# Two gated low-rank mixtures in a two-layer decoder: head columns first, dense product behind them, one gating chain per token tile

## The chip, the cores and the metric

The kernel runs on the 8 cores of one Trainium2 chip. Each core computes one tile of 128 of the 1024 output tokens: batch element c // 2, tile c % 2. The cores don't exchange data. The two cores of a batch element both compute all 256 tokens of it up to and through the second self-attention, and one tile each afterwards. The metric is the device time of the slowest core, in microseconds.

## The reference, cut to what matters

Two layers, post-norm, in float32. Each is a self-attention, a cross-attention to 64 context rows, and a mixture of low-rank adapters beside a dense product. The mixtures are what is changed here.

```python
x = layernorm(x + L0_attn(x)); x = layernorm(x + L0_xattn(x, ctx)); x = layernorm(x + L0_ffn(x))
x = layernorm(x + L1_attn(x)); x = layernorm(x + L1_xattn(x, ctx)); x = layernorm(x + L1_ffn(x))

def L0_ffn(x):                                   # x [4, 256, 512]; E = 8 experts, rank R = 16
    result = einsum('bnd,od->bno', x, W_base) + b_base
    probs = softmax(einsum('bnd,ed->bne', x, W_gate))
    top_p, top_i = top_k(probs, 2)
    route_w = sum(one_hot(top_i, 8) * (top_p / sum(top_p))[..., None], axis=-2)
    hw = einsum('bnd,erd->bner', x, A) * route_w[..., None]
    return result + einsum('bner,eor->bno', hw, B)               # SCALING is 1

def L1_ffn(x):
    base = einsum('bsd,od->bso', x, W_base) + b_base
    adapted = softmax(xf @ W_gate.T) - (sigmoid(xf @ W_thr + b_thr) * 0.125)[:, None]
    w = adapted * (adapted >= 0)
    w = w / where(sum(w) == 0, 1, sum(w))
    return base + einsum('ner,ne,eor->no', xf @ A_w, w, B_w) * 2.0
```

## The kernel before, in words

Each engine has a program of its own, written out by hand, and the engines meet at semaphores alone: an instruction waits for a count, and within an engine everything goes in the order written. There is no scheduler. `a0`, `x0`, `f0` are self-attention, cross-attention and mixture of layer 0, `a1`, `x1`, `f1` those of layer 1. In the profile their tiles are named a_, x_ and f_; GpSimd is `pool`.

Products keep float32 accuracy by splitting each operand into a rounded high part and the remainder (low), and adding three products: high x high, high x low, low x high (`products`, line 54). The high part is a copy on ScalarE, the low part a subtraction. For the weights, streamed by SyncE in batches of 4 chunks of 128x512 through 4 raw slots and 4 split slots, the subtraction is on GpSimd (`split_low`, line 164, tile `w_low`). A raw slot takes the next batch when its subtractions are done.

Between two stages stands a norm (class `Norm`): the output addition of the stage before, the moments on VectorE, the inverse root on GpSimd (line 232), the normalisation on VectorE (line 218), four transposes on TensorE (line 239), the high part on ScalarE (line 246, `xT_high`), the low part on VectorE. `norm.products` runs the products with the high part while the low part is made (lines 258, 259, then 264).

A mixture needs 128 adapter columns (8 experts x 16), 10 gate columns (8 logits, a threshold logit, one empty) and 512 dense columns for each token. Before, these 650 columns were one row cut at 512. Batch `f0_w` or `f1_w` of the stream held adapters, gates and the first 374 dense columns, which fill one bank `AB` for each tile. The last 138 dense columns (`rraw`, split in `rh`, `rl`) went to a bank `RB`. The up projection (`uraw`, `uh`, `ul`) went to a third, `YB`. VectorE then added the three to the residual rows. f0 works on two tiles of tokens, f1 on one. The gating of f0 was done for both tiles together, so it started when both had their logits. It is a chain of short instructions on VectorE with one exponential on ScalarE between them; after it TensorE transposes the weighted adapter columns (`hw`), ScalarE and VectorE split the result (`hth`, `htl`), and TensorE multiplies it by the up matrix.

`beside` names batches of layer 1's weights that are split during f0: `a1_q0` ahead of the gating, `a1_q1` behind it.

Of the kernel before, what the change touches and what calls it, by code (L numbers as in the profile page):

```python
# [1015 lines left out]
FIRST = D - ER - GATE  # L1016
REST = D - FIRST


def mixture_inputs(ctx, nc, tag):  # L1020

    shapes = {"rraw": [P, KT, REST], "uraw": [P, D], "bias": [P, D], "first": [P, NE, NE], "thr": [P, 1]}
    return ([ctx.enter_context(nc.sbuf_tensor(f"{tag}_{n}", shape, F)) for n, shape in shapes.items()],
            ctx.enter_context(nc.semaphore(tag + "_loaded")))


def mixture_load(sp, a, tag, inputs, thresholded):
    (rraw, uraw, bias, first, thr), loaded = inputs
    for dst, src in ((rraw[:], a[tag + "_rest"]), (uraw[:], a[tag + "_up"]),
                     (bias[:], a[tag + "_bias"].partition_broadcast(P)),  # L1030
                     (thr[:], a["f1_thr"].partition_broadcast(P)) if thresholded else (first[:], a["before"])):
# [3 lines left out]
def mixture(own, k, tag, a, inputs, before, norm, rows, tiles, banks, thresholded, beside):  # L1035
# [6 lines left out]
    def sb(name, shape, dt=F):  # L1042
        return own.enter_context(nc.sbuf_tensor(f"{tag}_{name}", shape, dt))

    (rraw, uraw, bias, first, thr), loaded = inputs
    rh, rl = sb("rh", [P, KT, REST], R), sb("rl", [P, KT, REST], R)
    uh, ul = sb("uh", [P, D], R), sb("ul", [P, D], R)
    lg = sb("lg", [P, tiles, GATE])
    hw = sb("hw", [P, tiles, ER])
    hth, htl = sb("hth", [P, tiles * P], R), sb("htl", [P, tiles * P], R)  # L1050
    nmax, z, ez, th, total, over_sum, inv = (sb(n, [P, tiles]) for n in "nmax z ez th total over_sum inv".split())
    e, rank, over, wt = (sb(n, [P, tiles, NE]) for n in ("e", "rank", "over", "wt"))
    more, ties = sb("more", [P, tiles, NE, NE]), sb("ties", [P, tiles, NE, NE])
    AB, RB, HB, YB = banks
    m = semaphores(k, tag, "w_hi w_lo a_ready rest_ready lg_out shifted exp_done z_done ez_done link "
                   "hw_done ht_ready ht_hi ht_lo bias_done base_done rest_done y_ready y_done")
    w.used[weights] = (m.a_ready, tiles)
    splits = ((rraw, rh, rl), (uraw, uh, ul))

    def wide(ap):  # L1060
        return ap[:].unsqueeze(2).to_broadcast([P, tiles, NE])
# [4 lines left out]
    def gpsimd(pool):  # L1066
        norm.inverse_roots(pool)
# [3 lines left out]
        pool.wait_ge(loaded, 64)  # L1071
# [15 lines left out]

# [989 lines left out]
```

## Time and profile before

| | us |
|---|---|
| median of 3 timed runs | 555.79 (555.24 to 568.59) |
| the profiled execution | 554.44 |
| its span, slowest core (core 7) | 552.6 |
| its span, fastest core (core 3) | 546.1 |
| TensorE busy in the span | 477.2 (86%) |
| VectorE busy | 288.3 (52%) |
| ScalarE busy | 305.7 (55%) |
| GpSimd busy | 316.3 (57%) |

The span goes from the first to the last instruction of a core. The shares are averages over six stages with different limits; what the two mixtures wait for is only seen in their own stretches, which are some 25 us around 240 and the last 20.

### The profile page before, as it was taken

How to read it: one execution, taken by the hardware profiler on the slowest of the kernel's cores; microseconds unless marked ns; L12 is line 12 of the kernel's file. 1: busy time of each engine (PE TensorE's matmuls, PEld its weight loads, DVE VectorE, ACT ScalarE, POOL GpSimd, SP SyncE). 2: the span in 40 equal slices, each digit the busy share in tenths (PEclk: the TensorE clock that was granted, in tenths of full speed). 3: DMA queues.
4: the chain of work that ended last, by engine and by line, in shares of the span. 5: the costliest groups of instructions: out<-in, count | busy, mean ns of one | idle time of the engine just before them, and what ended most of it. 6: DMA issues, size and time to landing. Idle time of an engine off the chain costs nothing.

```text
span 552.6 us, 8403 instructions; the slowest of 8 cores (546.1 to 552.6 us)
## 1 busy us (share of the span) xinstructions
PE 477.2 (86%) x2910; PEld 404.5 (73%) x2910; DVE 288.3 (52%) x643; ACT 305.7 (55%) x834; POOL 316.3 (57%) x282
## 2 busy tenths in 40 slices
PE   2788786699999996757999899999878999999964
PEld 1677673277777774535999799999756999999853
DVE  2378865236555556475256764645636254454533
ACT  2599973156555555132368577677641285666730
POOL 2176754026555559174059687786862076666862
PEclk9989999799999999785999999999989999999987
DMA  7951020714444445311104234324350056444100
GB/s 197 312 154 65 14 77 9 312 59 161 157 170 158 166 163 206 116 34 49 72 1 152 94 138 153 123 107 153 103 200 2 1 168 267 177 154 154 75 0 20
DMA packets 12825, 67.59 MB, mean 122 GB/s; under 512 B 2672, under 2 KB 3184, under 8 KB 5232
## 3 DMA queue, kind: packets, MB, share of 16 engines
q1 hardware_dynamic: 12784, 67.06, 34.3%
q8 instruction: 23, 0.38, 0.2%
q14 instruction: 18, 0.15, 0.1%
HBM read 66.80 MB, written 0.26 MB: 121 GB/s over the span
## 4 chain that ended last, share of the span: by engine, by line
PE 68%; DVE 11%; ACT 8%; POOL 5%; issue 4%; DMA 2%; SPq 1%; POOLq 0%; ACTq 0%; DVEq 0%
PE bank L54 44%; PE bank L1738 5%; POOL w_low L164 4%; PE bank L803 2%; PE bank L793 2%; PE bank L1760 2%; ACT a_pb L455 2%; ACT w_high L150 2%; DMA w_raw<-in_a_wq 1%; DVE a_ol L1416 1%; PE bank L832 1%; PE bank L617 1%; PE bank L264 1%; PE bank L258 1%; DMA w_raw<-in_x_wv 1%
## 5 line engine op out<-in xcount | busy, mean ns | idle before, releaser
L164 POOL TENSOR_TENSOR w_low<-w_raw,w_high 128x512 fp32r<-128x512 f32 x159 | 203.6, 1302 | 53.6 <-ACT w_high L150 53.5
L150 ACT ACTIVATE w_high<-w_raw 128x512 fp32r<-128x512 f32 x152 | 87.2, 632 | 5.3 <-DMA w_raw<-in_a_wq 5.2
L54 PE MATMUL bank<-xT_high,w_high 128*128 128x256 f32 (+1 forms) x176 | 51.4, 292 | 4.3 <-DVE w_low L167 4.2
L54 PE MATMUL bank<-xT_low,w_high 128*128 128x256 f32 (+1 forms) x176 | 50.9, 289 | 0.0
L54 PE MATMUL bank<-xT_high,w_low 128*128 128x256 f32 (+1 forms) x176 | 50.8, 289 | 0.0
L1288 POOL TENSOR_TENSOR a_pb<-a_pb,a_rinv 128x512 f32<-128x512 f32 (+1 forms) x32 | 25.8, 827 | 43.1 <-DVE a_rinv L1403 43.0
L1592 POOL TENSOR_TENSOR x_pb<-x_pb,x_rinv 128x640 f32<-128x640 f32 x16 | 20.1, 1253 | 37.5 <-DVE x_rinv L1701 37.5
L1341 ACT ACTIVATE a_pb<-bank,a_nmax 128x256 f32<-128x256 f32 x64 | 26.5, 419 | 25.8 <-DVE a_nmax L1395 24.6
L54 PEld LDWEIGHTS bank<-xT_high,w_high 128*128 128x128 f32 x176 | 34.3, 195 | 5.1 <-DVE w_low L167 4.5
L387 POOL TENSOR_TENSOR a_pb<-a_pb,a_rinv 128x512 f32<-128x512 f32 x24 | 25.0, 1040 | 20.1 <-DVE a_rinv L515 20.0
L54 PE MATMUL bank<-w_high,a_oh 128*128 128x512 f32 x72 | 30.2, 420 | 5.0 <-DVE a_ol L1417 5.0
L54 PEld LDWEIGHTS bank<-xT_low,w_high 128*128 128x128 f32 x176 | 34.3, 195 | 0.2
L54 PEld LDWEIGHTS bank<-xT_high,w_low 128*128 128x128 f32 x176 | 34.3, 195 | 0.0
L1738 PE MATMUL bank<-x_xT,w_raw 128*128 128x128 f32 x256 | 31.0, 275 | 0.0
L1738 PEld LDWEIGHTS bank<-x_xT,w_raw 128*128 128x128 f32 x256 | 30.3, 192 | 0.0
L455 ACT ACTIVATE a_pb<-bank,a_nmax 128x128 f32<-128x128 f32 (+1 forms) x64 | 26.3, 424 | 5.0 <-DVE a_nmax L484 4.6
L54 PE MATMUL bank<-w_low,a_oh 128*128 128x512 f32 x72 | 28.8, 401 | 0.0
L54 PE MATMUL bank<-w_high,a_ol 128*128 128x512 f32 x72 | 28.7, 399 | 0.0
L54 PE MATMUL bank<-w_high,xT_high 128*128 128x512 f32 (+1 forms) x68 | 28.4, 418 | 0.0
L935 DVE TENSOR_REDUCE x_qv<-x_q 128x4 f32<-128x512 f32 x16 | 10.6, 663 | 32.9 <-ACT x_q L860 32.9
L232 POOL TENSOR_TENSOR n_rs<-n_ve,minus_half 128x1 f32<-128x1 f32 x10 | 5.5, 548 | 38.1 <-DVE n_ve L214 38.1
L54 PE MATMUL bank<-w_high,xT_low 128*128 128x512 f32 (+1 forms) x68 | 26.9, 395 | 0.0
(287 smaller groups left out, 1403.3 us busy)
## 6 DMA issues: line engine op xcount, KB each, us to landing
w_raw<-in_x_wq SPq DMA_DIRECT2D x16, 1024.0 KB, 5.2
w_raw<-in_x_wo SPq DMA_DIRECT2D x16, 1024.0 KB, 5.5
w_raw<-in_a_wo SPq DMA_DIRECT2D x9, 1024.0 KB, 4.9
w_raw<-in_a_wq SPq DMA_DIRECT2D x8, 1024.0 KB, 5.2
w_raw<-in_x_wk SPq DMA_DIRECT2D x3, 1024.0 KB, 4.9
w_raw<-in_x_wv SPq DMA_DIRECT2D x3, 1024.0 KB, 4.9
w_raw<-in_f_w SPq DMA_DIRECT2D x2, 1024.0 KB, 4.8
w_raw<-in_a_wk SPq DMA_DIRECT2D x1, 1024.0 KB, 4.9
```

The lines of the kernel that those rows point to most:

```text
L54: last = nc.tensor.matmul(out, lhsT, rhs, start=start and i == 0, stop=stop and i == len(passes) - 1, skip_group_check=cover)
L150: self.nc.scalar.activation(self.high[:, slot, c], raw, ACT.Copy).then_inc(self.m.high_act, 1)
L164: self.nc.gpsimd.tensor_tensor(self.low[:, slot, c], raw, f32(self.high[:, slot, c]), ALU.subtract).then_inc(self.m.low_pool, 1)
L387: nc.gpsimd.tensor_tensor(pv, pv, rinv[:, u % PBUF, 0:n].unsqueeze(2).to_broadcast([P, n, wd]), ALU.mult).then_inc(m.p_done, 1)
L455: last = nc.scalar.activation(pv[:, i], SB[u % 3][:, i * wd:(i + 1) * wd], ACT.Exp, bias=nmax[:, u % PBUF, i:i + 1], accum_out=rsum[:, u % ...
L793: last = nc.tensor.matmul(SB[:, at:at + CTX], qT[:, h, t * P:(t + 1) * P], kT[:, u % QUARTER, u // QUARTER], start=True, stop=True)
L803: last = nc.tensor.matmul(UB[i][half_rows(j), :], vT[:, u % QUARTER, u // QUARTER], w.raw_chunk(f"x0_o{u}", 2 * i + j), start=True, stop=True)
L1288: last = nc.gpsimd.tensor_tensor(pv, pv, rinv[:, p % 2, :, q:q + 1].to_broadcast([P, 2, S - q * P]), ALU.mult)
L1341: last = nc.scalar.activation(pb[:, p % 2, j, q, q * P:], score(j, q), ACT.Exp, bias=nmax[:, p % 2, j, q:q + 1], accum_out=rsum[:, p % 2, ...
L1592: nc.gpsimd.tensor_tensor(pb[:, p % 2], pb[:, p % 2], rinv[:, p % 2].unsqueeze(2).to_broadcast([P, 2, KEYS]), ALU.mult).then_inc(m.p_done, 1)
L1738: last = nc.tensor.matmul(QB[p % 2][:, h * P:(h + 1) * P], weights[:, kt * HD:(kt + 1) * HD], xT[:, kt], start=kt == 0, stop=kt == KT - 1)
L1760: last = nc.tensor.transpose(bank, pb[:, p % 2, j, at:at + n], k.ident[:])
```

## The change

The 138 adapter and gate columns become a weight of their own, the head (`graw`, split in `gh`, `gl`), which takes the place of the last 138 dense columns among the inputs loaded early. The streamed batch holds all 512 dense columns. So the order on TensorE is `head`, then `base` (dense) with its accumulation left open, and `up` is added in the same bank `YB`, which makes one output addition instead of three. In f0 each tile has a gating chain of its own: `largest`, `exponentials`, `top_two`, `weighted`, `raised_high`, `raised_low`, with its own bank for the transposed columns. The subtraction of the maximum is now the bias of the exponential, the tie-break by index is a comparison with a table `floor` in place of three operations, and the weights are no longer multiplied out ahead of the product with the adapters. On GpSimd the splits of head and up weights are moved ahead of the inverse roots, in both mixtures, and the two chunks of `a1_q0` that it still splits in f0 wait for both tiles' weighted columns; the rest is left to the self-attention's program. On ScalarE the high parts of the head and up weights stand ahead of the activation's.

```diff
     def gpsimd(pool):
-        norm.inverse_roots(pool)
         for i, (raw, high, low) in enumerate(splits):
             pool.wait_ge(m.w_hi, i + 1)
             nc.gpsimd.tensor_tensor(low[:], raw[:], f32(high[:]), ALU.subtract).then_inc(m.w_lo, 1)
-        pool.wait_ge(loaded, 64)
+        norm.inverse_roots(pool)
         for t in range(tiles):
             pool.wait_ge(norm.m.tr, t + 1)
             nc.gpsimd.tensor_tensor(rows[:, t], rows[:, t], bias[:], ALU.add).then_inc(m.bias_done, 1)
         for name in beside[:1]:
-            w.split_low(pool, name, 3)
+            pool.wait_ge(m.hw_done, tiles)
+            w.split_low(pool, name, 1)
+    def exponentials(act, t):
+        act.wait_ge(m.nmax_done, t + 1)
+        nc.scalar.activation(e[:, t], logits(t), ACT.Exp, bias=nmax[:, t:t + 1]).then_inc(m.exp_done, 1)
+    def raised_high(act, t):
+        act.wait_ge(m.ht_ready, t + 1)
+        nc.scalar.activation(hth[:, t], HB[t][:, 0:P], ACT.Copy, scale=SCALING).then_inc(m.ht_hi, 1)
     def scalar(act):
-        for t in range(tiles):
-            norm.high(act, t)
         act.wait_ge(loaded, 64)
         for raw, high, _ in splits:
             nc.scalar.activation(high[:], raw[:], ACT.Copy).then_inc(m.w_hi, 1)
+        norm.high(act, 0)
+        exponentials(act, 0)
...
+        if tiles > 1:
+            norm.high(act, 1)
         for name in beside[:1]:
             w.split_high(act, name, 3)
...
+        if tiles > 1:
+            exponentials(act, 1)
+        for t in range(tiles):
+            raised_high(act, t)
+    def top_two(dve, t):
...
+        nc.vector.tensor_tensor(diff[:, t], other, own, ALU.subtract).then_inc(m.link, 1)
+        dve.wait_ge(m.link, at + 1)
+        nc.vector.tensor_tensor(more[:, t], diff[:, t], floor[:], ALU.is_gt).then_inc(m.link, 1)
...
+    def weighted(dve, t):
+        nc.vector.scalar_tensor_tensor(experts(hw[:, t]), experts(GB[t][:, 0:ER]), inv[:, t:t + 1],
+                                       rank[:, t].unsqueeze(2).to_broadcast([P, NE, RANK]), ALU.mult,
+                                       ALU.mult).then_inc(m.hw_done, 1)
...
+        largest(dve, 0)
+        norm.low(dve, 1)
+        dve.wait_ge(loaded, 64)
+        top_two(dve, 0)
+        weighted(dve, 0)
+        largest(dve, 1)
+        raised_low(dve, 0)
+        top_two(dve, 1)
+        weighted(dve, 1)
+        raised_low(dve, 1)
...
+        def base(t):
+            tok = slice(t * P, (t + 1) * P)
+            products(nc, YB[t][:], [(k.xh[:, kt, tok], k.xl[:, kt, tok], *w.parts(weights, kt)) for kt in range(KT)],
+                     stop=False).then_inc(m.base_ready, 1)
...
+        norm.transpose(pe, 0)
+        pe.wait_ge(m.w_lo, 2)
+        head(0).then_inc(m.head_ready, 1)
+        if tiles > 1:
+            norm.transpose(pe, 1)
+        w.wait(pe, weights)
+        base(0)
+        if tiles > 1:
+            head(1).then_inc(m.head_ready, 1)
+            raise_weighted(0)
+            base(1)
+            up(0)
+            raise_weighted(1)
+            up(1)
         else:
...
+            raise_weighted(0)
+            up(0)
```

How it moves the instructions, at three places. VectorE in f0, the gating, before (`f_lg` is a copy of the logits, `f_wt` first the shifted logits and later the weights):

```order
L1108 COPY f_lg<-bank 128x10 x2
L1115 TENSOR_REDUCE f_nmax<-f_lg 128x2
L1117 TENSOR_TENSOR f_wt<-f_lg,f_nmax 128x16
L1142 TENSOR_TENSOR f_ties<-f_e 128x128
L1143 TENSOR_TENSOR f_more<-f_e 128x128
L1145 TENSOR_TENSOR f_ties<-f_ties,f_first 128x128
L1148 TENSOR_TENSOR f_more<-f_more,f_ties 128x128
L1150 TENSOR_REDUCE f_over<-f_more 128x16
L1152 SCALAR_TENSOR_TENSOR f_rank<-f_over,f_e 128x16
L1154 TENSOR_REDUCE f_total<-f_rank 128x2
L1157 RECIPROCAL f_inv<-f_total 128x2
L1159 SCALAR_TENSOR_TENSOR f_wt<-f_rank,f_inv 128x16
```

and now, tile 0's chain and the start of tile 1's:

```order
L1123 TENSOR_TENSOR f_diff<-f_e 128x64
L1125 TENSOR_TENSOR f_more<-f_diff,f_floor 128x64
L1127 TENSOR_REDUCE f_over<-f_more 128x8
L1129 SCALAR_TENSOR_TENSOR f_rank<-f_over,f_e 128x8
L1131 TENSOR_REDUCE f_total<-f_rank 128x1
L1133 RECIPROCAL f_inv<-f_total 128x1
L1158 SCALAR_TENSOR_TENSOR f_hw<-bank,f_inv,f_rank 128x128
L1109 TENSOR_REDUCE f_nmax<-bank 128x1
L1113 SCALAR_TENSOR_TENSOR f_htl<-bank,f_hth 128x128
L1123 TENSOR_TENSOR f_diff<-f_e 128x64
```

The chain for two tiles in one has become two chains of seven short instructions, each on half the elements.

TensorE in f0, from the end of tile 0's chain on: before, all products stand ahead of both transposes.

```order
L54 MATMUL bank<-f_rh,xT_low 128x138
L1206 MATMUL bank<-ident,f_hw 128x128 x2
L54 MATMUL bank<-f_uh,f_hth 128x512
L54 MATMUL bank<-f_ul,f_hth 128x512
L54 MATMUL bank<-f_uh,f_htl 128x512
L54 MATMUL bank<-f_uh,f_hth 128x512
L54 MATMUL bank<-f_ul,f_hth 128x512
L54 MATMUL bank<-f_uh,f_htl 128x512
```

Now the same transposes stand apart, with `base(1)` between them (its last three of twelve rows are shown).

```order
L1207 MATMUL bank<-ident,f_hw 128x128
...
L54 MATMUL bank<-w_high,xT_high 128x512
L54 MATMUL bank<-w_low,xT_high 128x512
L54 MATMUL bank<-w_high,xT_low 128x512
L54 MATMUL bank<-f_uh,f_hth 128x512
L54 MATMUL bank<-f_ul,f_hth 128x512
L54 MATMUL bank<-f_uh,f_htl 128x512
L1207 MATMUL bank<-ident,f_hw 128x128
```

The dense product of tile 1 fills the time in which tile 0's columns are split, and the transposes of tile 1 wait behind `up(0)`.

GpSimd in f1, the end of its program, before (`n_rs` is the inverse root):

```order
L164 TENSOR_TENSOR w_low<-w_raw,w_high 128x512 x7
L232 TENSOR_TENSOR n_rs<-n_ve,minus_half 128x1
L1070 TENSOR_TENSOR f_rl<-f_rraw,f_rh 128x552
L1070 TENSOR_TENSOR f_ul<-f_uraw,f_uh 128x512
L1074 TENSOR_TENSOR own<-own,f_bias 128x512
```

and now:

```order
L164 TENSOR_TENSOR w_low<-w_raw,w_high 128x512 x7
L1069 TENSOR_TENSOR f_gl<-f_graw,f_gh 128x552
L1069 TENSOR_TENSOR f_ul<-f_uraw,f_uh 128x512
L232 TENSOR_TENSOR n_rs<-n_ve,minus_half 128x1
L1073 TENSOR_TENSOR own<-own,f_bias 128x512
```

The root, which the normalisation waits for, has moved behind two subtractions.

## Rows read from the trace of the kernel before

**Rows 1.** Spans and granted TensorE clock of the slowest core.
```profile
core 7: 552.6 us, clock 0.953
```

**Rows 2.** The chain that ended last, layer-0 mixture: start us, us, what.
```profile
231.23 0.61 ACT xT_high L246
...
237.34 0.95 PE bank L264 x4
...
238.31 0.18 DVE f_lg L1108
...
246.63 0.30 DVE f_hw L1162
...
250.34 0.70 DVE acc L1184
...
258.41 0.43 PE bank L258
...
264.44 2.85 PE bank L54 x24
```

**Rows 3.** Timeline, VectorE and GpSimd around that mixture: start us, us, instruction.
```profile
232.88 0.55 DVE L218 TENSOR_SCALAR acc<-acc,n_mv,n_rs 128x512 f32<-128x512 f32 x1
...
238.71 0.96 DVE L1117 TENSOR_TENSOR f_wt<-f_lg,f_nmax 128x16 f32<-128x16 f32 x1
...
242.34 1.23 DVE L1145 TENSOR_TENSOR f_ties<-f_ties,f_first 128x128 f32<-128x128 f32 x1
...
246.43 0.17 DVE L1159 SCALAR_TENSOR_TENSOR f_wt<-f_rank,f_inv 128x16 f32<-128x16 f32 x1
...
255.77 5.15 POOL L164 TENSOR_TENSOR w_low<-w_raw,w_high 128x512 fp32r<-128x512 f32 x4
...
256.01 1.32 DVE L218 TENSOR_SCALAR acc<-acc,n_mv,n_rs 128x512 f32<-128x512 f32 x1
```

**Rows 4.** Timeline, TensorE, two neighbouring 138-column matmuls of that mixture.
```profile
238.85 0.28 PE L54 MATMUL bank<-f_rh,xT_high 128*128 128x138 f32 x1
...
238.96 0.28 PE L54 MATMUL bank<-f_rl,xT_high 128*128 128x138 f32 x1
```

**Rows 5.** Stages by windows: us, busy us by engine, PEclk, DMA share, GB/s.
```profile
241.00:246.00 5.00, 0.37 (x4) 0.21 (x2) 4.85 (x6) 0.00 (x0) 4.96 (x4) 0.82 0.00 0
...
246.00:249.00 3.00, 1.09 (x3) 0.77 (x4) 2.33 (x9) 1.30 (x3) 0.00 (x0) 0.50 0.64 197
...
531.00:535.00 4.00, 0.19 (x1) 0.00 (x0) 1.94 (x5) 0.00 (x0) 3.75 (x4) 0.92 0.00 0
...
540.50:541.50 1.00, 1.00 (x5) 0.78 (x4) 0.00 (x0) 0.00 (x0) 1.00 (x1) 0.65 0.00 0
```

**Rows 6.** Timeline of the layer-1 mixture at the program's end.
```profile
534.20 0.55 POOL L232 TENSOR_TENSOR n_rs<-n_ve,minus_half 128x1 f32<-128x1 f32 x1
...
535.39 1.11 PE L239 MATMUL bank<-ident,own 128*128 128x128 f32 x4 [4.20 <-DVE own L218]
...
537.76 1.37 POOL L1070 TENSOR_TENSOR f_rl<-f_rraw,f_rh 128x552 fp32r<-128x552 f32 x1 [3.02 <-ACT f_rh L1083]
...
539.10 1.27 POOL L1070 TENSOR_TENSOR f_ul<-f_uraw,f_uh 128x512 fp32r<-128x512 f32 x1
...
542.14 0.22 DVE L1113 TENSOR_SCALAR f_z<-bank,f_thr 128x1 f32<-128x1 f32 x1 [4.28 <-PE bank L264]
...
544.74 0.29 DVE L1162 TENSOR_TENSOR f_hw<-bank,f_wt 128x128 f32<-128x128 f32 x1
...
547.12 0.69 DVE L1184 TENSOR_TENSOR own<-bank,own 128x512 f32<-128x512 f32 x1 [0.85 <-PE bank L54]
```

**Rows 7.** Timeline, VectorE and GpSimd elsewhere in layer 1.
```profile
282.71 1.61 POOL L1288 TENSOR_TENSOR a_pb<-a_pb,a_rinv 128x512 f32<-128x512 f32 x2 [21.79 <-DVE a_rinv L1403]
...
301.84 4.93 DVE L1416 CAST a_ol<-a_vml 128x2 fp32r<-128x2 f32 x1
...
421.01 2.11 DVE L218 TENSOR_SCALAR acc<-acc,n_mv,n_rs 128x512 f32<-128x512 f32 x1
```

More of the change, by code:

```diff
@@ L1027, in mixture_load @@
 def mixture_load(sp, a, tag, inputs, thresholded):
[L1028 to L1029 removed]
+    (graw, uraw, bias, floor, thr), loaded = inputs
+    for dst, src in ((graw[:], a[tag + "_head"]), (uraw[:], a[tag + "_up"]),
                      (bias[:], a[tag + "_bias"].partition_broadcast(P)),
[L1031 removed]
+                     (thr[:], a["f1_thr"].partition_broadcast(P)) if thresholded else (floor[:], a["floor"])):
         sp.dma_start(dst, src).then_inc(loaded, 16)
@@ new lines, in vector @@
+            over_threshold(dve)
+            weighted(dve, 0)
+            raised_low(dve, 0)
+            return
+        before.output(dve, 0)
+        norm.moments(dve, 0)
+        norm.normalise(dve, 0)
+        before.output(dve, 1)
+        norm.moments(dve, 1)
+        norm.low(dve, 0)
+        norm.normalise(dve, 1)
+        largest(dve, 0)
+        norm.low(dve, 1)
+        dve.wait_ge(loaded, 64)
+        top_two(dve, 0)
+        weighted(dve, 0)
+        largest(dve, 1)
+        raised_low(dve, 0)
@@ L1180, in output, with head @@
+        top_two(dve, 1)
+        weighted(dve, 1)
+        raised_low(dve, 1)
     def output(dve, t):
+        dve.wait_ge(m.bias_done, t + 1)
         dve.wait_ge(m.y_ready, t + 1)
-        dve.wait_ge(m.base_done, t + 1)
-        dve.wait_ge(m.rest_done, t + 1)
         nc.vector.tensor_tensor(rows[:, t], YB[t][:], rows[:, t], ALU.add).then_inc(m.y_done, 1)
     def tensor(pe):
-        def x(kt, t):
+        def head(t, then=None):
+            return norm.products(pe, t, GB[t][:, 0:HEAD], [(gh[:, kt], gl[:, kt]) for kt in range(KT)], then)
@@ L1192, in transpose_next, with up @@
+        def up(t):
+            pe.wait_ge(m.ht_lo, t + 1)
+            products(nc, YB[t][:], [(hth[:, t], htl[:, t], uh[:], ul[:])], start=False).then_inc(m.y_ready, 1)
+        norm.transpose(pe, 0)
+        pe.wait_ge(m.w_lo, 2)
+        head(0).then_inc(m.head_ready, 1)
+        if tiles > 1:
             norm.transpose(pe, 1)
-        norm.transpose(pe, 0)
         w.wait(pe, weights)
-        for t in range(tiles):
-            norm.products(pe, t, AB[t][:], [w.parts(weights, kt) for kt in range(KT)],
-                          transpose_next if t + 1 < tiles else None).then_inc(m.a_ready, 1)
```

187 lines of the change are left out of this document (72 added, 115 removed).

## The prediction

> **What bounds the kernel now.** I read the slowest core first [rows 1]: 552.6 us from first to last instruction, in an execution of 554.44 us, so 1.84 us lie around the span. Then I read the chain that ended last, where it crosses the two mixtures, since only there does the edit touch anything. In the layer-0 mixture (f0) that chain is serial [rows 2]. The first activation is rounded at 231.23, the logits of both tiles are there at 238.31, the weighted adapter columns at 246.63, and the first output addition starts at 250.34. The reader is to see that 8.3 us lie between logits and weighted columns, and that these are small VectorE operations. The timeline says why they are slow [rows 3]: a 128x16 addition takes 0.96 us and a 128x128 product 1.23 us while GpSimd runs `w_low`, and a 128x16 operation takes 0.17 us once GpSimd stands still. TensorE idles behind this, so its granted clock falls: 0.82 on average over 241 to 246 and 0.50 (the 1.2 GHz level) in the 3 us after it [rows 5]. The layer-1 self-attention therefore begins at half clock. Its 512-column matmuls are 0.43 us apart instead of 0.24 (0.95 for four), and its first query product starts only at 264.44 [rows 2]. From there on layer 1 is a periodic sequence; I take its length as fixed.
>
> The layer-1 mixture (f1) is the last thing in the program and works on one tile. It has another bound [rows 6]. GpSimd's root of the variance starts at 534.20 right behind the last `w_low`, the transposes run at half clock from 535.39, the logits are there at 542.14, the weighted columns begin at 544.74, and the output addition at 547.12.
>
> **f0, step by step**, on the time axis of the old trace. The parts of the head weights move ahead of the roots on GpSimd and ahead of `norm.high` on ScalarE. There they lie in a gap before 229 us, in which both engines wait for the end of the cross-attention, so they cost nothing. `head(0)` needs 12 matmuls of 138 columns, 0.11 us apart [rows 4]: 1.3 us from about 231.97, done at 233.5. Meanwhile GpSimd has no splits left in front of the bias addition, so this starts right behind the second root, together with `normalise(1)` (0.55 us at 232.88). The same operation beside a GpSimd subtraction took 1.32 us at 256.01 [rows 3]. I charge the difference, 0.8 us; its ends are 0 and 1.3. The second tile's transposes follow at 234.25 and `base(0)` at 234.7: 12 matmuls by 0.24, until 237.5. Then `head(1)`, 1.35, until 238.85. From there the links go in turn: maximum 0.2, exponential 0.25, the two parts of tile 0's transposed columns 0.3 each, so at 240.15 VectorE starts `top_two(1)`. GpSimd is now held back by its wait on `hw_done`, so each of the six links costs 0.17 to 0.22 plus 0.03, and the weighting 0.3 like `f_hw` [rows 2, 3]: 1.65, until 241.8. Beside this TensorE does `base(1)`, 2.8 us, until 241.8 as well, and `up(0)`, 0.7, until 242.5. Tile 1's transpose, its two parts (0.4 + 0.3 + 0.3) bring the first output addition to 243.55. Before it was at 250.34: **6.8 us gained**, with 6.0 and 7.6 as ends (contention twice or not at all). `raised_low(1)` stands ahead of that addition on VectorE and `a1_q0`'s second half behind the next roots on GpSimd; neither is late. The four subtractions of 5.15 us [rows 3] become six, until about 257, and their first user is the second query product, near 262.
>
> **The clock behind f0.** In the old trace TensorE stopped at 241.4 (0.37 us busy in the window from 241) and the grant fell at about 244.2 (0.36 of the 5 us at half level give 0.82); after the stop at 531.2 (0.19 us busy from 531) it fell at about 534.4 [rows 5]. That is 2.8 and 3.2 us of idleness. In the new order TensorE works until about 244.4 and gets the next transposes at 246.8. 2.4 us is less than either, so I take it that the clock stays at 2.4 GHz. Then 12 matmuls go at 0.24 rather than 0.43 (2.3 us) and the transposes save some 0.3: **2.6 us more**, with 0 as the other end.
>
> **f1, step by step.** Here GpSimd is not free. The two splits, 1.34 and 1.25 us apart, stood behind the root and now stand in front of it [rows 6]. Queued behind them are the root, `normalise(0)`, the transposes and everything after. The root goes from 534.20 to 536.8, the transposes from 535.39 to 538.0. `head(0)` begins 0.6 + 0.14 behind their end, at 539.85, and at half clock takes 12 x 0.22 = 2.65, until 542.5. `base(0)` stands on TensorE ahead of the transpose of the weighted columns: 5.1 us at half clock, 2.8 at full. In the old trace the grant rose at about 541.2 (0.65 over 540.5 to 541.5 [rows 5]), 5.8 us after the transposes began. The same distance gives 543.8, so three matmuls at 0.43 and nine at 0.24: 545.9. The gating is hidden behind this. It took 2.9 us from 542.14 and loses three steps of 0.2, so it ends near 545.0. From the weighted columns (545.03) to the output addition it was 2.1, so the addition comes at 548.0 instead of 547.12; if the clock returns 1.9 us later, as when counting from the products, at 548.8. **1.3 us lost**, taken between the two; ends: 0.3 gained (the clock returns at 541.2 as before, then the gating decides) and 2.5 lost (half clock throughout).
>
> **Sum.** -6.8 - 2.6 + 1.3 = -8.1 us: 554.44 becomes 546.3. The three timed runs have a median of 555.79, which is 1.35 above the profiled one. On that scale the forecast is **547.7 us**, 1.5% less. A measurement of this kernel tells about 2% from no change, so this would count as the same.
>
> **A rule of the Trainium skill beside the rows.** The rows have a short operation of VectorE last as long as GpSimd's, but also one CAST of two columns that took 4.93 us, as long as four subtractions in a row, and a `normalise` of 2.11 us behind four memsets [rows 7]. The Trainium skill, "SBUF — State Buffer", section "SBUF: two separate sides", says that the pair of ports shared by the two engines is an exclusive lock held for a whole instruction, by whoever starts first. By that rule `normalise(1)` in f0 would cost one bias addition, at most about 1.3 us, or nothing if VectorE is first, and the sum would be -7.6 to -8.9. The trace agrees for the 1.23 us products and not for the 4.93 us.
>
> **Rivals.** *The clock falls all the same.* For it: the new tile-wise order leaves TensorE with small pieces from 242 on. Against: the 2.4 us above. It gives -6.8 + 1.3 = -5.5, 550.3 us. Chance 0.30.
>
> *Everything falls well*: no contention in f0 (7.6), the clock kept (2.6), f1 0.3 faster: -10.5, 545.3 us. For it: VectorE might take the ports first at 232.88. Against: the head starts later in f1, and the clock there has to be lucky. Chance 0.10.
>
> *VectorE is locked out, and the kernel is slower than before.* The place is `normalise(1)` of the norm behind f0, which now meets six `w_low` in a row where it met four. If it had to sit through all of them, as the CAST did through four [rows 7], it would take 6 x 1.29 = 7.7 instead of 1.32: 6.4 lost, the clock's 2.6 as well. -6.8 + 6.4 + 1.3 = +0.9, 556.7 us. It decides from about five instructions on. Against: the same line met four of them at 256.01 and waited for one [rows 3]. Chance 0.04.
>
> *The change doesn't do what it says*: the self-attention starts earlier but is paced by its weights, and f0's gain is waited away. Then f1's 1.3 is left: 557.1 us. For it: GpSimd's splitting is moved later against TensorE. Against: GpSimd stood idle 21.79 us before its first scaling at 282.71 [rows 7]. Chance 0.04.
>
> The forecast keeps 0.52. The range runs from the best case to the worst sum of the bounds (-6.0, no clock, +2.5: -3.5, 552.3): **545.0 to 552.5**, which leaves out the two slow rivals and a little at each end. Faster by over 2% means under 544.7: no case reaches it, only what none of them counts, 0.07. Slower by over 2% 0.02, within 0.91.
>
> **What would show it.** In the new profile: `head(0)` done 1.5 us behind its start; VectorE's links near 0.2 us in both tiles; `normalise(1)` of f0 at 1.3 us; first output addition of f0 12.3 us behind the first `xT_high`; PEclk 1.00 through the start of the self-attention, whose first query product is 9.4 us earlier; in f1 the root 2.6 us behind the last `w_low`, and `base(0)` rather than VectorE in front of the transpose. The forecast is wrong if the clock falls, if VectorE meets GpSimd in the links after all, or if the self-attention's length is not fixed.

## The result, and the profile after

The changed kernel takes **552.87 us** (median of 8 runs, 551.49 to 554.33), the kernel before on the same chip 556.34. The ratio is 0.9943, 95% interval 0.9925 to 0.9961: faster by 0.6%, where 1.5% was forecast. In some runs the cores of one die are granted a lower clock and the kernel takes some per cent longer: medians here are of all runs (the kernel before had two such of eight, and without them its median is 556.13), while ratios, and the times of single runs given below, leave them out. The profiled execution of the changed kernel has these spans, where [rows 1] had 552.6 for its slowest core.

```profile
core 0: 550.4 us, clock 0.955
...
core 7: 549.2 us, clock 0.956
```

A span alone says little here, since the same core reaches the mixture several us earlier or later from one execution to the next, in code that the change doesn't touch: core 0 is at x0's output addition at 229.4 us here and at 221.7 us in the first of the experiments. So I cut every core's timeline at the same instructions: the first output addition of each stage, and the first query product of layer 1's self-attention (its first `L54` product). The distances, in us:

| stretch | before, all cores | after | forecast |
|---|---|---|---|
| x0's addition to f0's | 22.9 | 18.5 to 18.8 (cores 0, 1, 2, 3, 6), 17.3 to 17.4 (4, 5, 7) | 16.1 |
| f0's addition to the first query product | 13.6 to 14.0 | 12.2 to 12.3 (0, 1, 2, 3, 6), 13.3 (4, 5, 7) | 11.3 |
| query product to a1's addition | 150.0 to 151.0 | 150.9 to 151.1, but 147.3 to 147.4 on cores 3 and 6 | as before |
| a1's addition to x1's | 115.9 or 116.8 | 115.9 or 116.9 | as before |
| x1's addition to f1's | 15.7 to 15.9 | 17.7 to 18.4 | 17.2 |

The two kinds of core gain nearly the same in the end: 4.4 and 1.5 on the one, 5.6 and 0.6 on the other, less 2.2 to 2.4 in f1. Core 7 has all its terms in view: -5.6 - 0.6 + 0.9 - 0.9 + 2.4 = -3.8, and the medians differ by 3.5 (3.3 from the 556.13).

Now f0 on core 0, first the chain of waits (start us, us, what), which answers to [rows 2].

```profile
234.87 1.49 DVE acc L218
...
236.41 1.12 PE bank L239 x4
237.52 4.84 PE bank L54 x12
...
247.43 0.28 ACT f_hth L1084
...
247.95 0.69 DVE acc L1194
...
260.27 2.85 PE bank L54 x24
```

The reader is to see two things. `base(0)`, forecast at 2.8 us, takes 4.84. And the gating is gone from the chain: what stands between the last heads and the output addition is TensorE and the two short parts of tile 1. The timeline of VectorE and GpSimd in the same stretch answers to [rows 3]:

```profile
234.80 1.26 POOL L1073 TENSOR_TENSOR acc<-acc,f_bias 128x512 f32<-128x512 f32 x1
...
234.87 1.48 DVE L218 TENSOR_SCALAR acc<-acc,n_mv,n_rs 128x512 f32<-128x512 f32 x1
...
239.04 0.22 DVE L1125 TENSOR_TENSOR f_more<-f_diff,f_floor 128x64 f32<-128x64 f32 x1
...
240.15 0.35 DVE L1158 SCALAR_TENSOR_TENSOR f_hw<-bank,f_inv,f_rank 128x128 f32<-128x128 f32 x1
...
243.49 0.29 PE L1207 MATMUL bank<-ident,f_hw 128*128 128x128 f32 x1
```

The links are down to 0.22 us, as forecast, and `normalise(1)` pays 0.93 for its meeting with the bias addition, where 0.8 was charged. Tile 0's weighted columns are ready at 240.5 and TensorE takes them up at 243.49 (its row is the last of these): the chain that bound f0 before now has 3 us of slack. The windows answer to [rows 5] (us, busy us by engine, PEclk, DMA share, GB/s):

```profile
232.00:234.00 2.00, 0.70 (x5) 0.49 (x5) 1.93 (x4) 0.60 (x1) 0.00 (x0) 1.00 0.00 0
234.00:236.00 2.00, 1.79 (x12) 1.59 (x12) 1.89 (x4) 0.00 (x0) 1.72 (x2) 0.77 0.00 0
...
237.00:242.00 5.00, 5.00 (x15) 3.99 (x14) 2.11 (x8) 2.67 (x5) 1.29 (x1) 0.51 0.02 3
242.00:246.00 4.00, 4.00 (x26) 3.51 (x25) 1.60 (x9) 0.43 (x2) 0.00 (x0) 1.00 0.00 0
...
249.00:252.00 3.00, 0.67 (x5) 0.42 (x4) 2.17 (x6) 0.87 (x3) 0.55 (x1) 1.00 0.00 0
252.00:255.00 3.00, 2.35 (x6) 1.92 (x7) 2.78 (x5) 0.50 (x1) 2.16 (x3) 0.52 0.01 3
```

The granted clock is 1.00 until the head runs, falls at about 235.1 (0.46 of the two us at half level give 0.77) and stays at 0.50 while TensorE is fully busy with `base(0)`. Ahead of the fall TensorE had 0.70 us of work in two, then the first part of a head of light products. The fall comes on every core, 5.7 to 6.6 us behind x0's addition. Where it comes late, on cores 4, 5 and 7, the clock is back sooner, so f0 costs less there, and the gap behind f0 more.

In that gap it falls a second time on every core. On cores 0, 1, 2, 3 and 6 this comes 3.1 to 3.4 us after TensorE's last product of f0 (at about 252 on core 0), when the transposes are done. On cores 4, 5 and 7 it comes 1.6 to 1.8 us after it, before the transposes begin. Core 4, whose transposes start at 243.62:

```profile
241.50:243.00 1.50, 0.00 (x0) 0.00 (x0) 0.70 (x4) 0.71 (x2) 0.55 (x1) 1.00 0.00 0
243.00:246.00 3.00, 1.54 (x5) 1.20 (x6) 2.67 (x6) 0.60 (x1) 0.72 (x2) 0.51 0.00 0
```

f1 answers to [rows 6]:

```profile
524.95 4.97 POOL L164 TENSOR_TENSOR w_low<-w_raw,w_high 128x512 fp32r<-128x512 f32 x4 [2.03 <-ACT w_high L150]
...
529.88 1.34 POOL L1069 TENSOR_TENSOR f_gl<-f_graw,f_gh 128x552 fp32r<-128x552 f32 x1
...
532.40 0.54 POOL L232 TENSOR_TENSOR n_rs<-n_ve,minus_half 128x1 f32<-128x1 f32 x1
...
533.58 1.12 PE L239 MATMUL bank<-ident,own 128*128 128x128 f32 x4 [6.72 <-DVE own L218]
...
540.54 0.35 DVE L1158 SCALAR_TENSOR_TENSOR f_hw<-bank,f_inv,f_rank 128x128 f32<-128x128 f32 x1
542.84 0.27 PE L1207 MATMUL bank<-ident,f_hw 128*128 128x128 f32 x1
...
544.89 0.69 DVE L1194 TENSOR_TENSOR own<-bank,own 128x512 f32<-128x512 f32 x1 [1.14 <-PE bank L54]
```

The root waits 2.5 us behind the two splits, as forecast. The weighted columns are ready at 540.9 and TensorE takes them at 542.84, so `base(0)` stands ahead of the transpose, as forecast too. From the transposes to the output addition it is 11.3 us, where the forecast took 10.0 (10.8 in its second reading).

And a stretch that the prediction held fixed. The two-column CAST of [rows 7] took 4.93 us on core 7 before, and 4.93 to 4.96 on all eight cores. After the change it is so on six cores, but not on cores 3 and 6. Core 0, then core 3:

```profile
297.52 4.98 POOL L164 TENSOR_TENSOR w_low<-w_raw,w_high 128x512 fp32r<-128x512 f32 x4
...
297.58 4.94 DVE L1434 CAST a_ol<-a_vml 128x2 fp32r<-128x2 f32 x1
...
303.26 0.68 PE L54 MATMUL bank<-w_high,a_oh 128*128 128x512 f32 x1 [2.15 <-DVE a_ol L1435]
```

```profile
289.98 1.25 DVE L1434 CAST a_ol<-a_vml 128x2 fp32r<-128x2 f32 x1
291.14 0.68 DVE L1435 TENSOR_TENSOR a_ol<-bank,a_oh 128x510 fp32r<-128x510 f32 x1
```

Both start 0.06 to 0.07 us behind the first of four subtractions. One sits through all four, the other through one, and the stage is 3.5 to 3.8 us shorter where it does. Behind the long one TensorE waits 2.15 us, and its granted clock falls right behind that, at 303.4 on core 0; on cores 3 and 6 it is 1.00 from the first query product to a1's addition. The slowest core decides the time, so two lucky cores give the kernel nothing.

### The profile page after: what moved, and what is told of

Same layout as the page of the kernel before. It is cut to its first block, busy times and chain, and to the rows that moved or that the text cites. A ratio compares the mean times of both kernels' runs of the same rounds, so it can differ in the third digit from the quotient of the medians.

```text
span 550.4 us, 8394 instructions; the slowest of 8 cores (539.3 to 550.4 us)
## 1 busy us (share of the span) xinstructions
PE 481.1 (87%) x2910; PEld 406.5 (74%) x2910; DVE 280.9 (51%) x637; ACT 304.9 (55%) x836; POOL 316.4 (57%) x282
## 4 chain that ended last, share of the span: by engine, by line
PE 67%; DVE 11%; ACT 8%; POOL 5%; issue 4%; DMA 3%; SPq 1%; POOLq 0%; ACTq 0%; DVEq 0%
PE bank L54 45%; PE bank L1756 5%; POOL w_low L164 4%; PE bank L803 2%; PE bank L793 2%; ACT w_high L150 2%; PE bank L1778 2%; ACT a_pb L455 2%; DVE a_ol L1434 1%; DMA w_raw<-in_x_wv 1%; DMA w_raw<-in_a_wq 1%; PE bank L832 1%; PE bank L741 1%; ACT a_oh L477 1%; PE bank L617 1%
## 5 line engine op out<-in xcount | busy, mean ns | idle before, releaser
L54 PE MATMUL bank<-xT_high,w_high 128*128 128x256 f32 (+1 forms) x176 | 51.4, 292 | 3.7 <-DVE w_low L167 3.6
L54 PE MATMUL bank<-xT_low,w_high 128*128 128x256 f32 (+1 forms) x176 | 51.0, 290 | 0.0
L54 PE MATMUL bank<-xT_high,w_low 128*128 128x256 f32 (+1 forms) x176 | 51.0, 290 | 0.0
L54 PEld LDWEIGHTS bank<-xT_high,w_high 128*128 128x128 f32 x176 | 34.3, 195 | 4.5 <-DVE w_low L167 3.9
L54 PE MATMUL bank<-w_high,xT_high 128*128 128x512 f32 (+1 forms) x80 | 35.9, 448 | 0.0
L54 PE MATMUL bank<-w_high,a_oh 128*128 128x512 f32 x72 | 30.6, 425 | 5.7 <-DVE a_ol L1435 5.7
L54 PEld LDWEIGHTS bank<-xT_low,w_high 128*128 128x128 f32 x176 | 34.3, 195 | 0.2
L54 PEld LDWEIGHTS bank<-xT_high,w_low 128*128 128x128 f32 x176 | 34.3, 195 | 0.0
L54 PE MATMUL bank<-w_low,xT_high 128*128 128x512 f32 (+1 forms) x80 | 33.6, 419 | 0.0
L54 PE MATMUL bank<-w_high,xT_low 128*128 128x512 f32 (+1 forms) x80 | 33.4, 418 | 0.0
L54 PE MATMUL bank<-w_low,a_oh 128*128 128x512 f32 x72 | 29.1, 404 | 0.0
L54 PE MATMUL bank<-w_high,a_ol 128*128 128x512 f32 x72 | 28.9, 401 | 0.0
```

Source lines behind the costliest of these rows:

```text
L54: last = nc.tensor.matmul(out, lhsT, rhs, start=start and i == 0, stop=stop and i == len(passes) - 1, skip_group_check=cover)
```

## The experiments

All are edits of the changed kernel, except the last. "f0" is the distance from x0's first output addition to f0's, "f1" that from x1's to f1's. Where an expectation counts from the "last" output addition, its numbers are counted from the first all the same.

### The root ahead of the splits in f1

```diff
     def gpsimd(pool):
+        if thresholded:
+            norm.inverse_roots(pool)
         for i, (raw, high, low) in enumerate(splits):
...
-        norm.inverse_roots(pool)
+        if not thresholded:
+            norm.inverse_roots(pool)
```

> The changed kernel, with the inverse root ahead of the two splits again on GpSimd, in the layer-1 mixture alone. From the cross-attention's output addition to the mixture's it is 15.7 to 15.9 us on the cores of the kernel before and 17.7 to 18.4 in the changed one. Theory A (the two subtractions in front of the root cost their own 2.6 us, and nothing makes up for it): the stretch falls by 2.0 to 2.6, to 15.4 to 16.2, and the kernel gains about 2.3 us against the changed one, near 550.5. Theory B (the loss is the dense product standing in front of the transpose of the weighted columns, at half clock): the head starts earlier, but the clock is then low for longer, so the stretch stays above 17.

Measured: 550.23 us, ratio to before 0.9895 (0.9853 to 0.9937). f1 takes 15.5 to 15.9 us on six cores and 16.7 to 16.8 on two, instead of 17.7 to 18.4. On core 0 the root now runs right behind the last `w_low`, and the normalisation meets a split:

```profile
522.33 0.55 POOL L232 TENSOR_TENSOR n_rs<-n_ve,minus_half 128x1 f32<-128x1 f32 x1
...
522.92 1.56 DVE L218 TENSOR_SCALAR own<-own,n_mv,n_rs 128x512 f32<-128x512 f32 x1 [1.74 <-POOL n_rs L232]
...
524.53 1.12 PE L239 MATMUL bank<-ident,own 128*128 128x128 f32 x4 [5.22 <-DVE own L218]
```

So on six cores the place of the root is the whole of f1's loss, although `L218` pays 1.0 us here. On the other two, 4 and 6, some 1 us of it stays: there the granted clock is back 14.3 to 14.6 us behind x1's addition, on the six 11.8 to 12.6. It also shows that the rest of the change (one output addition, the shorter chain) brings f1 next to nothing: 15.6 on core 0 against the 15.7 to 15.9 of before.

### Idle products around the first head in f0

Seven 512-column products on a bank that nobody reads at that point.

```diff
         norm.transpose(pe, 0)
+        if tiles > 1:
+            w.wait(pe, weights)
+            filler(3)
         pe.wait_ge(m.w_lo, 2)
         head(0).then_inc(m.head_ready, 1)
         if tiles > 1:
+            filler(4)
             norm.transpose(pe, 1)
```

> The changed kernel, with seven idle matmuls of 512 columns in f0, whose result nobody reads: three in the gap ahead of the first head, four between it and the second tile's transposes. In the changed kernel the granted clock falls on all eight cores about 6 us behind the cross-attention's output addition, during or right before the dense product of tile 0. Theory A (it falls because TensorE does so little around the head: 138-column products and two gaps): with the gaps filled PEclk stays 1.00 there, the dense product takes 2.8 us instead of up to 5.1, and the stretch between the two output additions, 17.3 to 18.8 in the changed kernel, falls to about 16.4. Theory B (the fall is an aftermath of the idle time before 224 us and would come anyway): the clock falls as before and the stretch stays at 17.3 to 18.8 or grows by up to 0.5.

Measured: 551.71 us, ratio 0.9909 (0.9868 to 0.9951). f0 is 16.02 to 16.04 us on all eight cores, the forecast's 16.1. The windows of core 0, whose `base(0)` lies in the second row and whose gap behind f0 is in the last but one:

```profile
229.00:232.00 3.00, 2.61 (x18) 2.17 (x19) 2.82 (x7) 0.60 (x1) 0.94 (x2) 1.00 0.00 0
232.00:237.00 5.00, 5.00 (x28) 4.00 (x28) 3.34 (x10) 2.95 (x6) 2.18 (x2) 1.00 0.02 3
...
245.00:248.00 3.00, 1.68 (x6) 1.24 (x7) 2.85 (x7) 0.60 (x1) 0.85 (x2) 0.62 0.00 0
248.00:251.00 3.00, 3.00 (x9) 2.25 (x9) 1.22 (x1) 0.00 (x0) 3.00 (x3) 0.50 0.01 3
```

Useless work made f0 1.3 to 2.8 us shorter. The missing gain of f0 is the clock, and the clock falls for want of TensorE's work around the head. Behind f0 it falls as ever.

### Both bias additions behind both transposes

```diff
-            pool.wait_ge(norm.m.tr, t + 1)
+            pool.wait_ge(norm.m.tr, tiles)
```

> The changed kernel, with both bias additions of f0 held back on GpSimd until the second tile is transposed. Theory A (normalise of tile 1 took 1.48 us instead of 0.55 because the bias addition held the shared ports): it takes 0.55 again, the second tile's transposes come 0.9 us earlier, and the stretch between the output additions falls by 0.9, perhaps by 2 more where the shorter gap keeps the clock. Theory B (the wait has other reasons): normalise stays near 1.5 us and nothing changes. The second bias addition now meets the links of tile 0's gating, whose slack of 3 us should hide it.

Measured: 552.29 us, ratio 0.9917 (0.9888 to 0.9947). `normalise(1)` is back at 0.55 us, and the transposes follow it:

```profile
233.01 0.55 DVE L218 TENSOR_SCALAR acc<-acc,n_mv,n_rs 128x512 f32<-128x512 f32 x1
233.62 0.66 PE L239 MATMUL bank<-ident,acc 128*128 128x128 f32 x4
```

f0 is 15.21 us on cores 1 to 4 and 16.5 to 16.6 on the others, where the changed kernel had 17.3 to 18.8: more than the contention's 0.9. On the four cores with 15.21 the clock never fell. On the others it fell 5.3 to 6.2 us behind x0's addition and was soon back. Heavy products start 0.9 us earlier here; why that kept the clock on four cores and not on the others, the rows don't tell. Core 5:

```profile
232.00:235.00 3.00, 2.22 (x18) 1.92 (x16) 2.46 (x7) 0.79 (x2) 0.55 (x1) 0.94 0.00 0
235.00:238.00 3.00, 3.00 (x10) 2.42 (x9) 1.74 (x3) 2.49 (x6) 2.36 (x2) 0.50 0.00 0
```

With 15.21 at full clock and 0.93 for the contention, the changed kernel's own order would be 16.1 us at full clock. The 16.03 of the idle products says the same: there the second tile's transposes start 6.99 us behind x0's addition, as in the changed kernel (6.97), so the idle products delay nothing and the clock alone differs.

### GpSimd not held back by the weighted columns

```diff
         for name in beside[:1]:
-            pool.wait_ge(m.hw_done, tiles)
             w.split_low(pool, name, 1)
```

> The changed kernel, without GpSimd's wait for both tiles' weighted columns ahead of its two weight subtractions in f0. Theory A (holding GpSimd back is what makes the links short): the two subtractions now run beside the links of tile 0, some of which grow from 0.2 to about 1.2 us; tile 0's chain has 3 us of slack, so the stretch between the output additions grows by 0 to 0.5 only, and the gain of the change would not rest on the hold. Theory B (the slack isn't there): it grows by 1 to 2.5 us.

Measured: 552.9 us, ratio 0.9937 (0.9912 to 0.9961), with f0 at 17.3 to 17.4 on six cores and 18.5 to 18.6 on two. Tile 0's chain meets the two subtractions, and two of its links pay for it:

```profile
238.27 2.57 POOL L164 TENSOR_TENSOR w_low<-w_raw,w_high 128x512 fp32r<-128x512 f32 x2
238.47 1.20 DVE L1124 TENSOR_TENSOR f_more<-f_diff,f_floor 128x64 f32<-128x64 f32 x1
...
239.96 0.91 DVE L1128 SCALAR_TENSOR_TENSOR f_rank<-f_over,f_e 128x8 f32<-128x8 f32 x1
```

From its first link to its last the chain takes 1.7 us longer, which its slack swallows. Theory A. The quiet links that the prediction counted on are real, and worth nothing here: in the new order f0 hangs on TensorE.

### The two-column CAST on ScalarE

```diff
                 nc.scalar.activation(oh[:, i % KEEP, :, LAST:].rearrange("p h a -> p (h a)"), f32(vmh[:, g]), ACT.Copy)
+                if i == 0:
+                    act.wait_ge(m.mean_lo, 1)
+                nc.scalar.activation(ol[:, i % KEEP, :, LAST:].rearrange("p h a -> p (h a)"), f32(vml[:, g]), ACT.Copy)
...
-                nc.vector.tensor_copy(ol[:, i % KEEP, :, LAST:].rearrange("p h a -> p (h a)"), f32(vml[:, g]))
```

> The changed kernel with one instruction moved: the two-column CAST a_ol<-a_vml of the layer-1 self-attention goes from VectorE to ScalarE, behind the copy of its high part. In the traces so far its second occurrence takes 4.94 to 4.96 us on some cores (through four GpSimd w_low) and 1.25 us on others, and cores of the latter kind need 159.6 us from the last f0 output addition to the first a1 output addition instead of 163.1 to 164.7. Theory A (the cast held up by GpSimd delays the stage): all cores take about 159.6 and the whole is 3 to 4 us under the changed kernel, about 549 to 550. Theory B (the cast is a symptom; the stage is paced by something else): 163 to 164 as before, about 553.

Measured: 548.25 us in one run, where the kernel before took 557.44 and 557.95 on the same chip. This run and the next three have no ratio, so I go by their stages. From the query product to a1's addition it is 145.0 to 145.2 us on four cores and 145.9 to 146.6 on the other four, whose granted clock was 0.81 for 7 to 12 us of the stretch, instead of 151.0 or 147.3. On core 4 the copy takes 0.23 us and nothing waits:

```profile
288.86 0.23 ACT L1384 ACTIVATE a_ol<-a_vml 128x2 fp32r<-128x2 f32 x1
...
289.61 0.69 DVE L1437 TENSOR_TENSOR a_ol<-bank,a_oh 128x510 fp32r<-128x510 f32 x1
289.77 5.06 POOL L164 TENSOR_TENSOR w_low<-w_raw,w_high 128x512 fp32r<-128x512 f32 x4
```

Theory A holds, and by more than it asked: 5.9 us. 3.7 of it is what the short CAST gives already. The rest is left to the 1.25 us of that one and to the later ones, which took 0.2 to 1.2 each on VectorE; no run takes these apart.

### Idle products behind f0 as well

```diff
             raise_weighted(1)
             up(1)
+            for _ in range(8):
+                nc.tensor.matmul(HB[0][:], uh[:, 0:P], uh[:], start=True, stop=True)
```

> The earlier kernel with idle 512-column products around the first head (3 and 4) gets eight more behind the last up product of f0, on a bank that nobody reads, so that TensorE isn't idle while VectorE makes the output addition and the next norm. Theory A (the clock falls behind f0 because TensorE has no work there): the granted clock stays at 1.00 into the self-attention, its first 12 products go 0.24 apart and the first query product comes 2 to 2.6 us earlier behind f0's output addition; the distance from f0's last output addition to a1's falls from 163.1 to 164.6 to about 161 to 162.5. Theory B (the start of the self-attention is hidden by a later wait): the start is earlier and the distance is the same, the sum 551.7 as without the eight.

Measured: 548.48, 550.48 and 552.47 us. From f0's addition to the first query product it is 11.3 us on all eight cores, against 13.6 to 14.0 before and 12.2 to 13.3 after. The clock of core 0:

```profile
245.00:248.00 3.00, 1.98 (x10) 1.17 (x8) 2.17 (x6) 0.84 (x2) 0.55 (x1) 1.00 0.00 0
248.00:251.00 3.00, 2.63 (x13) 1.96 (x14) 2.31 (x4) 0.00 (x0) 2.69 (x3) 1.00 0.01 3
```

Behind the query product some 151 us (151.0 to 151.6) follow as ever (147.3 to 147.8 on the two cores with the short CAST), so the earlier start is kept: theory A. The forecast's 2.6 us was the right price of the clock behind f0, and the changed kernel gets 1.5 or 0.6 of it.

### The dense product ahead of both heads

In f0 `base(0)` goes where the light head stood, tile 1's transposes between its high-part and low-part matmuls, then both heads, `base(1)`, the transposed columns and `up`. ScalarE and VectorE make both tiles' parts ahead of the gating.

```diff
         norm.transpose(pe, 0)
+        if tiles > 1:
+            w.wait(pe, weights)
...
+            for kt in range(KT):
+                wh, wl = w.parts(weights, kt)
+                nc.tensor.matmul(YB[0][:], k.xh[:, kt, tok], wh, start=kt == 0, stop=False)
+                nc.tensor.matmul(YB[0][:], k.xh[:, kt, tok], wl, start=False, stop=False)
+            norm.transpose(pe, 1)
...
+            head(0).then_inc(m.head_ready, 1)
+            head(1).then_inc(m.head_ready, 1)
+            base(1)
+            raise_weighted(0)
+            raise_weighted(1)
+            up(0)
+            up(1)
+            return
         pe.wait_ge(m.w_lo, 2)
         head(0).then_inc(m.head_ready, 1)
```

> In f0 the dense product of tile 0 stands ahead of both heads on TensorE (its eight high-part matmuls ahead of the second tile's transposes), as 512-column work where the light head stood, with ScalarE and VectorE making both tiles' parts before the gating. Theory A (what costs f0 its 2.3 to 3.5 us is that the light head is alone between two idle gaps, so that the dense product behind it runs at half clock): the clock holds at 1.00 and the distance from x0's last output addition to f0's is about 15.7 us instead of 17.3 to 18.7, although the gating starts later. Theory B (the order head first is what gains; a later gating is exposed): 19 to 20 us.

Measured: f0 15.96 to 15.99 us on all eight cores; the kernel took 551.31, 552.99 and 554.25 us. The windows of core 0 through f0:

```profile
232.00:236.00 4.00, 2.84 (x13) 1.92 (x14) 3.69 (x6) 0.60 (x1) 1.81 (x2) 1.00 0.00 0
236.00:241.00 5.00, 5.00 (x37) 4.63 (x38) 2.23 (x9) 2.54 (x6) 1.30 (x1) 1.00 0.01 3
```

Theory A. Putting the head first, the change's leading idea, costs f0 1.3 to 2.8 us against the opposite order, and all by the clock: with idle products around the head it takes 16.03, the same as here. So what gains in f0 is the rest, the short chains per tile beside dense work, in one bank. That is by elimination; no run takes these apart.

### The three edits together

Late bias additions, root first in f1, CAST on ScalarE.

> Three edits on the changed kernel at once: both bias additions of f0 wait for both tiles' transposes, the root of f1 stands ahead of the splits again, and the two-column CAST of the layer-1 self-attention is on ScalarE. If the gains add: f0 15.2 to 16.6 us, the self-attention about 159.6, f1 15.6; against the changed kernel's 552.9 that is 2.5 + 3.8 + 2.3 = 8.6 less, about 544 to 546. If the cast is only a symptom: about 548.

Measured: 545.53, 548.70 and 549.98 us where 544 to 546 was expected, with f0 at 15.2 or 16.5 to 16.7, the query product to a1's addition 145.0 to 145.2 on four cores but 147.7 to 147.8 on cores 0 to 3, f1 15.5 to 16.8. The stages come about as expected on cores 4, 6 and 7 (core 5 keeps 1 us in f1). Cores 0 to 3 lost 2.6 us in the self-attention without a long CAST, to the clock. Cores 0 and 4 in the same stretch:

```profile
297.00:313.00 16.00, 16.00 (x94) 14.67 (x92) 6.33 (x18) 10.03 (x34) 13.54 (x13) 0.81 0.41 133
```

```profile
297.00:313.00 16.00, 16.00 (x109) 14.64 (x109) 7.40 (x21) 11.36 (x37) 14.50 (x14) 1.00 0.39 133
```

TensorE is busy throughout on both, at a granted clock of 0.81 on the one and 1.00 on the other. The single cores that are slow in this stretch in the runs below were granted 0.81 in it too; what brings it about isn't in the rows.

### The same with idle products, and again without

> The three edits of the previous combination (late bias additions, root first in f1, two-column CAST on ScalarE), and the idle 512-column products around the first head and behind the last up product of f0. Theory A (the clock and the cast are independent causes, and their gains add): f0 15.1 to 15.3 us on every core, the self-attention 157 to 158 us from f0's last output addition to its own first, f1 15.5; about 9 to 10 us under the changed kernel, 543 to 545. Theory B (with the cast gone the clock's gain behind f0 is hidden): the self-attention 158.5 as without the idle products, the whole 1.3 us more.

Measured: **542.24 us**, ratio 0.9762 (0.9738 to 0.9786), the fastest of all. The clock is 1.00 through f0 and the start of the self-attention on every core, the distance from f0's addition to a1's 156.3 to 156.8 us on six cores and 158.2 to 158.3 on two (2 and 3, at 0.81 for 15 us of it): the cast's gain and the clock's add, as in theory A. f1 took 15.4 to 16.8 us, not 15.5 throughout, and f0 missed its expected 15.2 by 0.8. On core 1 the four idle products stand in front of the transposes, while `normalise(1)` had ended at 234.66:

```profile
234.11 0.55 DVE L218 TENSOR_SCALAR acc<-acc,n_mv,n_rs 128x512 f32<-128x512 f32 x1
...
234.60 1.14 PE L1219 MATMUL bank<-w_high 128*128 128x512 f32 x4
235.57 0.60 PE L239 MATMUL bank<-ident,acc 128*128 128x128 f32 x4
```

So with the contention gone four is too many: the transposes start 6.90 us behind x0's addition, and 6.04 without idle products.

> The combination of three edits without idle products again, beside the one with them and beside the kernel before on the same chip, for a ratio. Its stages are expected as in its first profile: f0 15.2 or 16.5 to 16.7, the self-attention 158.5 to 161, f1 15.5 to 16.8; about 547 us, ratio 0.980 to 0.985.

Measured: 545.44 us, ratio 0.9797 (0.9761 to 0.9833). f0 is 15.21 on two cores and 16.5 to 16.7 on six; from the query product on it is 145.0 to 145.2, and 148.4 to 148.5 on cores 2 and 3, at 0.81 for twice 15 us. By the stages the idle products are worth 2.7 us on the six cores (0.6 in f0, 2.1 behind it) and 0.3 on the two. The medians differ by 3.2, but cores 2 and 3 are the slowest of the profiled execution, so part of that is their clock.

### The CAST alone, on the kernel before

> The kernel before, with nothing of the change, and the two-column CAST of the layer-1 self-attention on ScalarE. If the cast's hold-up is independent of the change to the mixtures, the self-attention takes about 5 us less here too, from the 163.9 to 164.7 us of the kernel before to 158 to 160, and the whole 3.5 to 5 us less than the kernel before. If it depends on where the mixture ends: less than 1 us.

Measured: 551.92 us, ratio 0.9922 (0.9899 to 0.9945). f0 22.9 as before, and from the query product to a1's addition 145.1 to 145.2 us on six cores, 146.8 to 147.0 on two (0 and 1, at 0.81 for 15 us of it), instead of 150.0 to 151.0. f1 takes some of it back: on five cores the clock falls a second time ahead of f1's output addition, and f1 is 16.7 to 17.2 us there, on the other three 15.0 to 15.4, where it was 15.7 to 15.9. Moving one instruction on two columns gains 0.8% without the change, where the change gained 0.6%; the two intervals overlap.

## Why the prediction was wrong, step by step

The forecast was 547.7 us in a range of 545.0 to 552.5, and the result is 552.87. The kernel came out faster but less so than 2%, as forecast. The size is off by more than half: 3.5 us of 8.1.

**Links, contention, GpSimd behind f0: right.** The links went from 0.96 and 1.23 to 0.22, `head(0)` took 1.8 us for a forecast 1.5 because its end is at half clock, `normalise(1)` took 1.48 for a forecast 1.3, and the six `w_low` behind f0 cost the next `normalise(1)` 1.49, not 7.7, so that rival fell. One inference was missing: with the chain hidden behind `base(1)`, the quiet links don't matter, as the experiment without the hold shows.

**"`base(0)` ... 12 matmuls by 0.24, until 237.5": wrong.** It took 4.84 us on the slowest core and the first output addition came 14.7 us behind the first `xT_high`, not 12.3. The prediction asked about TensorE's clock only where TensorE stops. It never asked it of the new front of f0, where a light head between two waits replaced the 512-column products that had stood there. The idle products show it (16.03), and so does the opposite order (15.97 on core 0). The term was 6.8 with 6.0 as its low end; measured 4.4 or 5.6, and 6.9 with the clock held by idle products. The low end took in the contention twice and not one half-clock `base(0)`, for which [rows 2] held the price: 0.95 for four against 0.43 for one.

**"I take it that the clock stays at 2.4 GHz": wrong.** It fell behind f0 on every core. The argument took the idleness before two falls of one core, 2.8 and 3.2 us, for what a fall takes, and a gap of 2.4 us for short enough. The gap ahead of the transposes was even shorter, 2.1 us, but on cores 4, 5 and 7 the clock fell 1.6 to 1.8 us into it. On the other five it fell 3.1 to 3.4 us after TensorE's stop, behind 0.6 us of transposes. So how long TensorE had stood didn't tell when the clock would fall. This was the first rival, with 0.30. Of the 2.6 us, 1.5 or 0.6 came, since the clock also rose sooner than before.

The Trainium skill, "TensorE: Matmul & The Clock Gate", section "A second HAM failure mode: psum-queue depth-cycling", tells of a kernel whose TensorE only idles briefly between groups of matmuls, yet often enough for the clock to swing between its levels. The trace agrees: the fall at 235.1 on core 0 came with no gap over 0.8 us since x0's last product.

**f1, +1.3: the right mechanism, mis-sized.** Measured 2.2 on core 0. The splits ahead of the root cost 2.4 there, all of it given back when the root goes first (15.6 against 18.0). The forecast let the clock return 5.8 us behind the transposes, as before; it returned at about 542.3, 8.7 us behind them, so all of `base(0)` but its end ran at half clock.

**"I take its length as fixed": wrong, though not in a way that moved the result.** The self-attention has two lengths, 151 and 147.3 us from its first query product, by the fate of one CAST. The row was in front of me in [rows 7] as an oddity of 4.93 us on VectorE; I didn't ask what waits behind it.

With the measured terms the sum closes: -4.4 - 1.5 + 2.2 = -3.7 on the one kind of core, -5.6 - 0.6 + 2.4 = -3.8 on the other, against 3.5 between the medians. The range missed by 0.4 us. Its worst sum, -3.5, is just what was measured; it was laid from a median of 555.79, and the kernel before came out at 556.34 over eight runs, so the miss of the range is no more than this difference. That the worst sum came near is luck: it held no gain of clock behind f0, of which 1.5 or 0.6 came, and a full-clock `base(0)`, which cost 2.0 more.

## What to carry to other kernels

When an order is changed so that light matmuls stand where heavy ones stood, price what follows at TensorE's low clock as well, and let the range reach there. Don't take a gap for safe because two earlier falls of the clock came after longer ones: here falls came from 1.6 to 3.4 us after TensorE's stop. Once a chain is hidden, ask what is late next before counting what shortens it. And read rows of a tiny operation with a long duration for what waits behind them: here one of them was worth about as much as the rewrite of two mixtures.

## What the runs showed of the hardware

A CAST of two columns on VectorE, started right behind the first of four GpSimd subtractions (0.04 to 0.11 us in all cases), took either 1.23 to 1.27 us (8 times) or 4.93 to 4.97 us (56 times), in the 64 places of the eight kernels that keep it there (core by core), with nothing between. The distance from GpSimd's start doesn't decide, as the short ones lie at 0.06 to 0.09 us among the others; what does isn't visible in the rows. On ScalarE the same copy took 0.19 to 0.24 us.

The Trainium skill, "SBUF — State Buffer", section "SBUF: two separate sides", has the pair of ports shared by VectorE and GpSimd go to whichever starts first, for its whole instruction. The trace agrees for the 1.25 us, `normalise(1)` (1.48) and the links without the hold (1.20, 0.91), each of which lasted to about the end of one instruction of GpSimd. The 4.94 us are more than that rule's one instruction: there VectorE waited through four in a row.

TensorE's granted clock was 0.51 on core 0 while TensorE was busy for all of 237 to 242, and stayed 1.00 when seven products that nobody reads were put around the head ahead of that. So work of no use can pay for itself, by 1.3 to 2.8 us here. Besides the levels of 1.00 and 0.50, cores were granted 0.81 for stretches of some 4 to 16 us in the self-attention in some of the runs, with TensorE busy throughout.
